# Adapter-A product with blocks of x1 as weights, four transposes, and B rows of gate and up gathered apart

### What does this kernel compute?

```python
x = x + L0_ffn(L0_cond(x, subjects))        # x1: per-subject mix, base weight + routed experts

def lora_add(base, inp, A, B):              # adapter of each sample, rank 16, SCALE 0.5
    t = einsum('bri,bni->bnr', A[idx], inp)
    return base + einsum('bor,bnr->bno', B[idx], t) * SCALE
gate = lora_add(x1 @ W_gate.T, x1, A_gate, B_gate)   # F = 1376
up   = lora_add(x1 @ W_up.T,   x1, A_up,   B_up)
down = lora_add((silu(gate) * up) @ W_down.T, silu(gate) * up, A_down, B_down)
out  = x1 + L1_ffn(down)                    # clusters choose rows of a dense product
```

### Which lines change?

`lora` now takes a block of 128 tokens of x1 as weights and streams the ranks of that block's four samples, gate's 64 and up's 64, high part and low part side by side: one matmul of 256 columns and one of 128 for each block and feature chunk. VectorE adds the two halves into `lora_tok` (tokens on the partitions); a new step `lora_turn` transposes its four blocks on TensorE, VectorE masks the outcome once, and rounding goes by halves of the partitions. In odd blocks gate's and up's ranks change places, so up's B rows are gathered rotated by 64, with a gather of their own. `turn`, `base` and `lora` 1 stand earlier in the list, and the first tile's `turn` later.

```diff
-    + ... [("turn", 0)] + [("base", m) for m in range(KD)] + [("lora", u) for u in range(2)]
+    + ... [("turn", 0)] + [("base", m) for m in range(KD)] + [("lora", u) for u in range(2)] \
+    + [("lora_turn", 0)]
...
-        8: ([("route", 0)], [], []),
-        9: ([("turn", 0)], [("base", 0)], [("base", 1), ("prep_a", 0)]),
-        10: ([("base", 2)], [("base", 3)], [("lora", 0)]),
+        8: ([("route", 0)], [], [("turn", 0)]),
+        9: ([("base", 0)], [("base", 1)], [("base", 2), ("prep_a", 0)]),
+        10: ([("base", 3)], [("lora", 0)], [("lora", 1)]),
...
         yield "down", c - 1, t
         if c == FC - 1 and n:
-            yield "lora", 1, n
+            yield "lora_turn", 0, n
...
-        ("small", 2), ("early_base", 0), ("early_base", 1), ("early_base", 2), ("early_base", 3), ("turn", 0),
-        ("first_a", 0), ("early_base", 4), ("early_base", 5), ("early_base", 6), ("early_base", 7),
+        ("small", 2), ("early_base", 0), ("early_base", 1), ("early_base", 2), ("early_base", 3),
+        ("early_base", 4), ("early_base", 5), ("early_base", 6), ("turn", 0), ("first_a", 0), ("early_base", 7),
...
-                for w in range(NW):
-                    nc.gpsimd.indirect_dma_start(
-                        b_raw[:, a, w, :], None, b_gu,
+                for q in range(2):
+                    for w in range(NW):
+                        nc.gpsimd.indirect_dma_start(
+                            b_raw[:, a, w, q * P:(q + 1) * P], None, b_rows,
...
# ScalarE
-                    elif step == "lora":
+                    elif step == "lora_turn":
                         act.wait_ge(spare_free, t.count(SPARE, USE[step, j] + 1))
-                        wait(act, pe[("gate", "up")[j]], t.count(FC, 0))
-                        copy(gu_hi[j][:], ranks[:, j, :]).then_inc(hi["lora"], 1)
...
+                        for q in range(2):
+                            wait(act, pe[("gate", "up")[q]], t.count(FC, 0))
+                            for place, raw in zip(rank_halves(gu_hi[q], q), rank_halves(ranks[:, 1, :], q)):
+                                last = copy(place, raw)
+                            last.then_inc(hi["lora"], 1)
...
# VectorE
                     elif step == "lora":
                         dve.wait_ge(pe["lora"], t.count(2, j + 1))
-                        masked(ranks[:, j, :], front_bank(t, step, j))\
...
+                        both = front_bank(t, step, j)[:].rearrange("p (b m n) -> p b n m", b=2, m=2)
+                        nc.vector.tensor_reduce(lora_tok[:, 2 * j:2 * j + 2, :], both, AX.X, ALU.add)\
+                            .then_inc(spare_free, 1)
+                    elif step == "lora_turn":
+                        dve.wait_ge(pe["lora_turn"], t.count(1, 1))
+                        nc.vector.tensor_tensor(
+                            ranks[:, 1, :].rearrange("p (b n) -> p b n", b=BLK),
+                            spare[:].rearrange("p (b n) -> p b n", b=BLK),
...
+                        for q in range(2):
+                            dve.wait_ge(hi["lora"], t.count(2, q + 1))
+                            for place, raw, high in zip(*(rank_halves(x, q) for x in
+                                                          (gu_lo[q], ranks[:, 1, :], gu_hi[q]))):
+                                last = minus(place, raw, high)
+                            last.then_inc(lo["lora"], 1)
...
# TensorE
+            def lora_block(to, t, k, b, first):
+
+                at, col = slice(b * P, (b + 1) * P), (b * KD + k) * P
+                nc.tensor.matmul(to.rearrange("p (m n) -> p m n", m=2), x1_hi[t.par][:, k, at],
+                                 da_both[:, :, col:col + P], start=first, stop=False, skip_group_check=True)
+                return nc.tensor.matmul(to[:, 0:P], x1_lo[t.par][:, k, at], da_hi[:, col:col + P], start=False,
+                                        stop=k == KD - 1, skip_group_check=True)
...
-                        for v in range(NW):
-                            at = (v * 2 * KD + 2 * k + j) * P
-                            mm = product(to[:, v * WIN:(v + 1) * WIN], cols(da, at, at + P),
-                                         chunk3((x1_hi[t.par], x1_lo[t.par]), k, v * WIN, (v + 1) * WIN),
-                                         k == 0 and v == 0, k == KD - 1)
+                        for b in (2 * j, 2 * j + 1):
+                            mm = lora_block(to[:, b % 2 * 2 * P:(b % 2 + 1) * 2 * P], t, k, b,
+                                            k == 0 and b % 2 == 0)
+                elif step == "lora_turn":
+
+                    passed(ten)
+                    for b in range(BLK):
+                        mm = nc.tensor.transpose(spare[:, b * P:(b + 1) * P], lora_tok[:, b, :], ident[:])
```

More of the change, by code:

```diff
@@ L49 @@
     + [step for b in range(2) for step in (("cond", 2 * b + 3), ("head", b), ("cond", 2 * b + 4))] \
-    + [("cond", 7), ("head", 2), ("head", 3)] + [("turn", 0)] + [("base", m) for m in range(KD)] + [("lora", u) for u in range(2)]
+    + [("cond", 7), ("head", 2), ("head", 3)] + [("turn", 0)] + [("base", m) for m in range(KD)] + [("lora", u) for u in range(2)] \
+    + [("lora_turn", 0)]
 USE = {step: n for n, step in enumerate(FRONT_STEPS)}
@@ L192, in first_steps @@
         ("first_base", 1), ("head_sum", 3), ("first_base", 2), ("spread", 0), ("first_base", 3), ("route", 0),
-        ("small", 2), ("early_base", 0), ("early_base", 1), ("early_base", 2), ("early_base", 3), ("turn", 0),
-        ("first_a", 0), ("early_base", 4), ("early_base", 5), ("early_base", 6), ("early_base", 7),
+        ("small", 2), ("early_base", 0), ("early_base", 1), ("early_base", 2), ("early_base", 3),
+        ("early_base", 4), ("early_base", 5), ("early_base", 6), ("turn", 0), ("first_a", 0), ("early_base", 7),
         ("first_a", 1), ("base", 0), ("base", 1), ("base", 2), ("base", 3),
-        ("first_w", GATE), ("lora", 0), ("first_w", UP), ("lora", 1)))
+        ("first_w", GATE), ("lora", 0), ("first_w", UP), ("lora", 1),
+        ("lora_turn", 0)))
 def adaln_ffn_kernel(nc, x_rows, x_cols, subj_rows, lora_rows, lora_index, cond_w, base_w, base_b, router_w,
@@ L225, in adaln_ffn_kernel @@
         ag_raw = sb("ag_raw", [P, SPT, KD * 2, RANK])
-        da_hi, da_lo = pair("da", [P, KD * N])
+        da_both = sb("da", [P, 2, KD * N], F32R)
+        da_hi, da_lo = da_both[:, 0, :], da_both[:, 1, :]
         bd_hi, bd_lo = pair("bd", [P, NW, D])
@@ L261, in adaln_ffn_kernel @@
         hw_tok = hw[:].rearrange("p (b n) -> p b n", b=BLK)
+        lora_tok = hw[:].rearrange("p (b n) -> p b n", b=BLK)
         bias0 = sb("bias0", [P, KD])
@@ L265, in adaln_ffn_kernel @@
         rank_mask = sb("rank_mask", [P, SPW, SEQ])
+        block_mask = sb("block_mask", [P, SPB, SEQ])
         mix_mask = sb("mix_mask", [P, SPB, SEQ])
@@ L280, in adaln_ffn_kernel @@
         subj_row = sb("subj_row", [P, TILES * BLK], U32)
-        lora_i = sb("lora_i", [P, TILES * NW], I32)
-        lora_row = sb("lora_row", [P, TILES * NW], U32)
+        lora_i = sb("lora_i", [P, 2, TILES * NW], I32)
+        lora_row = sb("lora_row", [P, 4, TILES * NW], U32)
         subj_now = sb("subj_now", [P, 2, BLK], U32)
-        lora_now = sb("lora_now", [P, 2, NW], U32)
+        lora_now = sb("lora_now", [P, 2, 4, NW], U32)
         index_i = sb("index_i", [1, BATCH], I32)
@@ L322, in adaln_ffn_kernel @@
         pe = {q: sem("pe_" + q) for q in ("gate", "up", "down", "cond", "head", "turn",
-                                          "base", "lora", "final", "cluster", "cl_turn", "dense", "best",
+                                          "base", "lora", "lora_turn", "final", "cluster", "cl_turn", "dense", "best",
                                           "rows")}
@@ L384, in adaln_ffn_kernel, with by_block, adapter_places, rank_halves @@
         assign_f = onehot = s[0:CL, 0, :]
-        def by_window(x):
-            return x[:].rearrange("p (w g s r) -> p w g s r", w=NW, g=2 * KD, s=SPW)
-        ag_by_window = ag_raw[:].rearrange("p (w s) g r -> p w g s r", w=NW)
+        def by_block(x):
+            return x.rearrange("p (b g s r) -> p b g s r", b=BLK, g=2 * KD, s=SPB)
+        ag_by_block = ag_raw[:].rearrange("p (b s) g r -> p b g s r", b=BLK)
+        def adapter_places(x, b):
+            if b % 2 == 0:
+                return [(by_block(x)[:, b], ag_by_block[:, b])]
+            place, raw = (v[:, b].rearrange("p (k q) s r -> p k q s r", q=2) for v in (by_block(x), ag_by_block))
+            return [(place[:, :, 1 - q], raw[:, :, q]) for q in range(2)]
+        def rank_halves(x, q):
+            half = P // 2
+            for odd in range(2):
+                low_rows = q == odd
+                rows = slice(0, half) if low_rows else slice(half, P)
+                yield x[rows].rearrange("p (v b n) -> p v b n", v=NW, b=2)[:, :, odd]
+        b_rows = b_gu.rearrange("n (q p) -> (n q) p", q=2)
         x_blocks = x_rows.rearrange("(b p) d -> b p d", p=P)
```

(102 more changed lines are left out.)

### What did one profiled run look like?

How to read it: one execution, slowest core, us unless ns; L and a number is a source line. 1 busy time by engine, 2 the same in 40 slices (tenths; PEclk the granted TensorE clock), 3 DMA queues, 4 the chain that set the end, 5 groups by cost and what they waited for, 6 DMA issues and landing times.

```text
span 1288.8 us, 20611 instructions
## 1 busy us (share of the span) xinstructions
PE 1278.9 (99%) x6883; PEld 1106.5 (86%) x6883; DVE 733.4 (57%) x1419; ACT 562.3 (44%) x1049; POOL 233.4 (18%) x271
## 2 busy tenths in 40 slices
PE   8999999999999999999999999999999999999998
PEld 7888888888888888888888888888888888888887
DVE  6556546665466555665466555656466645554553
ACT  3444434453354434544354434534355434442452
POOL 5322102121122211231121311231111111210000
PEclk9999999999999999999999999999999999999999
DMA  5653424543354434543354434534354333551494
GB/s 163 212 166 115 140 89 148 157 126 114 93 175 125 138 91 137 159 138 100 104 168 129 134 98 135 158 112 127 103 154 130 126 108 111 162 171 58 151 346 150
DMA packets 129243, 177.88 MB, mean 138 GB/s; under 512 B 48561, under 2 KB 65586, under 8 KB 127090
## 3 DMA queue, kind: packets, MB, share of 16 engines
q1 hardware_dynamic: 117874, 147.98, 36.9%
q0 software_dynamic: 11264, 28.59, 7.4%
HBM read 152.38 MB, written 24.12 MB: 137 GB/s over the span
## 4 chain that ended last, share of the span: by engine, by line
PE 98%; DVE 1%; ACT 0%; issue 0%; DVEq 0%
PE bank L1214 31%; PE bank L1215 30%; PE bank L1216 30%; PE bank L1319 2%; PE bank L1309 1%; PE bank L1410 1%; PE bank L1321 1%; PE bank L1231 1%; PE bank L1232 1%; PE bank L1311 1%; PE bank L1330 0%; PE bank L1384 0%; DVE da_lo L919 0%; DVE base_lo L919 0%; ACT da_hi L745 0%
## 5 line engine op out<-in xcount | busy, mean ns | idle before, releaser
L666 POOL DMA_INDIRECT b_raw<-b_gu,lora_now x176 | 166.8, 948 | 884.7 <-DVE bup_lo L919 819.0
L1214 PE MATMUL bank<-act_hi,wdown_hi 128*128 128x512 f32 x352 | 140.3, 399 | 0.0
L1214 PE MATMUL bank<-x_hi,wgate_hi 128*128 128x512 f32 x352 | 140.2, 398 | 0.0
L1214 PE MATMUL bank<-x_hi,wup_hi 128*128 128x512 f32 x352 | 138.6, 394 | 0.0
L1215 PE MATMUL bank<-x_lo,wup_hi 128*128 128x512 f32 x352 | 137.8, 391 | 0.0
L1215 PE MATMUL bank<-x_lo,wgate_hi 128*128 128x512 f32 x352 | 137.7, 391 | 0.0
L1215 PE MATMUL bank<-act_lo,wdown_hi 128*128 128x512 f32 x352 | 137.7, 391 | 0.0
L1216 PE MATMUL bank<-x_hi,wgate_lo 128*128 128x512 f32 x352 | 137.3, 390 | 0.0
L1216 PE MATMUL bank<-act_hi,wdown_lo 128*128 128x512 f32 x352 | 137.3, 390 | 0.0
L1216 PE MATMUL bank<-x_hi,wup_lo 128*128 128x512 f32 x352 | 136.9, 389 | 0.0
L745 ACT ACTIVATE wup_hi<-w_raw 128x512 fp32r<-128x512 f32 x88 | 55.6, 632 | 171.3 <-PE bank L1216 171.3
(11 more groups left out here) (253 smaller groups left out, 3157.9 us busy)
## 6 DMA issues: line engine op xcount, KB each, us to landing
w_raw<-w SPq DMA_DIRECT2D x264, 256.0 KB, 2.7
ag_raw<-a_gu SPq DMA_DIRECT2D x128, 64.0 KB
d_raw<-x_cols SPq DMA_DIRECT2D x32, 256.0 KB, 4.7
x_scratch<-d_raw SPq DMA_DIRECT2D x32, 256.0 KB, 2.2
x_raw<-x_rows SPq DMA_DIRECT2D x30, 256.0 KB, 2.7
d_scratch<-d_raw SPq DMA_DIRECT2D x7, 1024.0 KB, 5.0
ad_raw<-a_dn SPq DMA_DIRECT2D x112, 48.0 KB, 1.8
ad_raw<-a_dn SPq DMA_DIRECT2D x128, 40.0 KB, 1.8
```

The source lines that it names most:

```text
L666: nc.gpsimd.indirect_dma_start(b_raw[:, a, w, :], None, b_gu, bass.IndirectOffsetOnAxis(lora_now[:, rows.par, w:w + 1], 0), element_offset ...
L1214: nc.tensor.matmul(out, w[0], x[0], start=first, stop=False, skip_group_check=True)
```

### What were the times without the change?

| what | value |
|---|---|
| median of 3 runs | 1289.99 us (1289.52 to 1291.09) |
| profiled execution: its time, its span | 1290.38 us, 1288.8 us |
| TensorE busy | 1278.9 us (99%) |
| VectorE, ScalarE, GpSimd busy | 733.4 (57%), 562.3 (44%), 233.4 us (18%) |
| granted TensorE clock, mean | 0.997 |
| TensorE in the chain that ended last | 98% |
| TensorE's longest wait | 3.4 us, once, for `hw` of the first tile (at 26 to 29 us) |
| matmul 128x512 starts in the first tile | 0.43 us apart from 30.21 to 35.05 us, 0.23 us apart around that |
| ScalarE copy and VectorE subtraction of 128x512 | 632 and 693 ns |
| gathers of B | 176, 948 ns each on GpSimd |

### What happened to the run time?

New time over old: 1.0119, so slower.

The changed kernel takes 1305.17 us (1304.36 to 1306.81, 4 runs) against 1289.8 us for the kernel before in the same session: ratio 1.0119, 95% interval 1.0101 to 1.0136, so 15.4 us slower. The forecast was 1297.5 us, range 1289 to 1304.

A forecast was written before the change was run, and what follows sets the result against it. TensorE, busy 99% of the span, was taken to bound the kernel. Per tile 1.1 + 1.4 - 1.5 = +1.0 us, seven times +7 us, plus about 0.5 us in the first tile, gave 1297.5 us, range 1289 to 1304.

The forecast's parts named there:

- TensorE bounds the kernel, so each new wait is paid in full: TensorE, busy 99% of the span: work removed is gained, each new wait paid once at each of seven hand-overs.
- The new form saves about 1.5 us of TensorE's work per tile: Lora steps: 5.76 us removed, 3.8 us added, transposes delay by 0.45 us; TensorE's work falls about 1.5 us per tile.
- The waits cost 1.1 and 1.4 us: Each hand-over: TensorE waits about 1.1 us for the turn's input and about 1.4 us for the gate ranks.
- The first tile loses about 0.5 us: First tile: base products fill the 3.4 us wait, x1 still waits, reduction and transposes stand bare before gate 0: +0.5 us.
- a clock fall only after the short waits: TensorE after the new gaps: a clock fall like that after the 3.4 us wait would make it worse than forecast.
- The doubled gathers fit into GpSimd's idle time: GpSimd: the doubled gathers fit into its idle time; no cost was added for them.
- The way to the other side: VectorE's queue reaches both inputs early, both waits vanish, 1.5 us gained eight times: about 1278 us; faster had chance 0.13.

### Why the prediction had the direction right and the size wrong

The main cause of the slowdown is two new waits of TensorE at each of the seven hand-overs from tile to tile, 1.23 and 1.88 us each time, against 1.6 us of work saved: 10.7 us in all. The first tile lost another 3.6 us. One wait is at the turn (TensorE's transposes of `hw`), moved ahead of the down step, where its input is not ready; the other is `gate` of chunk 0, which waits for ranks that are masked and rounded behind the down step's rounding. With the router step, which makes the turn's input, moved earlier, the first wait vanished and the kernel took 1297.23 instead of 1305.17 us. With mask and rounding moved ahead of the down step's rounding the second vanished and it took 1293.7 us. With both moves it took 1284.51 us, 20.7 us less, and 0.51% (0.32 to 0.70%) less than the kernel before. The forecast added 7.5 us and the traces lost 14.1; of the 6.6 us between, 3.5 lie in the hand-overs and 3.1 in the first tile.

- *TensorE bounds the kernel, so each new wait is paid in full.* Right. Between the start of `up` in the first tile and that in the last hand-over the two moves saved 8.6 and 12.3 us alone and 21.0 us together, against 7 x 1.23 = 8.6 and 7 x 1.88 = 13.2 us of waits (0.1 us of the second was left at each hand-over). The whole times give 8.0, 11.5 and 20.7 us; in the traces the first tile's length differs by up to 2.5 us from run to run.
- *The new form saves about 1.5 us of TensorE's work per tile.* Right: two lora steps took 3.7 for 5.76 us and the transposes cost 0.44 us, 1.6 us in all. With both waits away a hand-over was 1.5 us shorter than before the change. The new form of the product is better; what lost was its place in the lists.
- *The waits cost 1.1 and 1.4 us.* The mechanism was right, the sizes too low, and this is the first of two terms that failed: 1.23 and 1.88 us from start to start, so a hand-over lost 1.5 us where 1.0 was forecast, 3.5 us over seven. In the last hand-over TensorE could take the gate ranks 5.0 us after the down step instead of 4.6, although the mask began 0.1 us sooner than taken. Two ScalarE copies of 64x256 took 0.84 us and two VectorE subtractions 0.85 us, where 0.65 and 0.75 were taken; and from the mask to ScalarE, back to VectorE and on to TensorE another 0.04, 0.04 and 0.15 us passed, which the sum put at nothing. At the turn, too, 0.10 us passed between the end of `hw` and the transposes, and the first matmul behind the second wait was followed 0.07 us late.
- *The first tile loses about 0.5 us.* This is the second term that failed, and by its own size the worst: it lost 3.6 us. The forecast saw that x1 would still come late and that reduction and transposes would stand bare, but it did not price what TensorE's gap does to its clock. TensorE stood idle for 5.9 us and then ran the whole lora step at a granted clock of 0.51, 1.2 GHz instead of 2.4. The Trainium skill, "TensorE: Matmul & The Clock Gate", Part 1, describes a clock gate that holds an idle array at half rate and lets activity release it; the granted clock of 0.51 after the gap and 1.00 later agrees. The lora step was over at 48.4 us, 1.2 us later than before, although its matmuls are fewer. Then came 1.7 us until the transposes started, and transposes and `gate` took 0.7 us more than `gate` alone had. The forecast named a clock fall only after the short waits, where it did not come: the granted clock reads 1.00 from 60 us to 1200 us.
- *What of the first tile is clock and what is chain* is only partly settled. With 22 matmuls filling the gap the lora step ran at 1.00 and ended 2.7 us earlier, but a later wait of 2 us was followed by half rate, and `gate`'s end gained only 0.9 us; the time, 1304.12 us, is not clearly below 1305.17. Half rate behind that second wait came in three of the five traces with this first tile unfilled, and `up` started at 53.4 to 55.9 us, so the first tile lost 2.8 to 5.3 us. By an estimate, with full clock in both places `up` would start at 52.0 us (transposes at 47.85 us with the gap filled, plus the 4.12 us from there to `up` at full clock): of the 3.6 us about 2.2 would be clock and 1.3 chain. No run had both places at full clock. A part of the chain is VectorE's queue again: the second reduction began 0.9 us after the lora step's end, behind the rests of `up`'s weights and B rows. That is read from the trace and was not tried by itself. With the first tile's order put back the half rate was spread over both places and the time was 1305.04 us, so the order of that list is not the cause.
- *The doubled gathers fit into GpSimd's idle time.* Right. With one gather for both, which leaves out the rotation of up's rows, GpSimd was busy for 236 instead of 435 us and the kernel took 1305.38 us.
- *The way to the other side was that VectorE reaches both inputs early enough, about 1278 us.* As the change was made it did not. The two moves that make it so brought 1284.5 us; of the 6.5 us between, 4.3 are the first tile, which loses 2.8 us there, where this case counted a gain of 1.5.

The Trainium skill, "PSUM — Partial Sum Buffer", section "Engine vs sequencer instructions", calls the queues of ScalarE and VectorE strict first-in first-out. The second wait agrees: the mask began 2.40 us after the transposes that feed it, and 0.64 us after them once it stood ahead of the down step's rounding, which without any change of work took 11.5 us off.

### What carries over to other kernels?

When TensorE is saturated and a step gets cheaper, check where each of its results is consumed, and walk the helper engines' lists from that point: the saving was 1.6 us per hand-over, and two places in the lists cost 3.1 us. An operation that TensorE waits for should stand ahead of rounding work that is needed only later, since a queue serves in order. Price a wait from start to start and not by its idle time, count what passes from engine to engine, and price a gap like the 5.9 us here also by the matmuls that run at half rate after it.

### What was not expected of the hardware?

- A 128-column matmul behind a 256-column one is not half as dear. A pair took 0.23 us (32 matmuls in two lora steps of 1.80 us, 16 pairs), while two 256-column matmuls, which stream a third more columns, took 0.24 us.
- Operations on 64 partitions and 256 elements are as long as those on 128 partitions: two 64x256 subtractions on VectorE took 0.85 us, one 128x256 0.42 us. Cutting the ranks into halves of the partitions halved the data and saved no time.
- A gather of 512-byte rows cost GpSimd no less than one of 1 KB rows: 1049 against 948 ns.
- The same short wait was followed by either clock. Behind the first tile's lora step TensorE waited for the reductions for 1.64 us (changed kernel) and 1.95 us (both moves) and went on at 1.00, 4.1 us from the transposes to `up`; behind 1.94 to 1.96 us in three other traces with the same first tile it went on at half rate at first, 5.5 us. After the filled gap, too, it was 0.51 at 47.8 to 51.2 us. Why was not settled.
